# Routing weights on x^T instead of on the expert products: an eight-core MoE-attention layer

## The chip, the cores and the metric

One Trainium2 chip, 8 cores, one launch. Each core computes one of the eight sequences alone: 512 tokens of width 128. The metric is the device time of the slowest core in microseconds (us).

## What is computed

```python
def _L0_ffn_ref(hidden_states, sim_matrix, gates, q_proj, k_proj, v_proj, o_proj):
    rw = _gating(hidden_states, sim_matrix, gates)          # softmax over the active of 16 experts
    q = jnp.einsum('bte,bted->btd', rw, jnp.einsum('btc,ecd->bted', hidden_states, q_proj))
    # k and v in the same way; head dimension 64
    scores = jnp.einsum('bqd,bkd->bqk', q, k) * scale       # causal softmax, then attn = probs @ v
    mixed = attn[:, :, None, :] * rw[..., None]
    return jnp.einsum('bted,edc->btc', mixed, o_proj)
xn = _layernorm(x, axis=-1)
x = x + _L0_attn_ref(xn, ...) + _L0_ffn_ref(xn, ...)        # attn_ref: causal linear attention, 16 heads
```

The gate takes cosines of a token with the columns of `sim_matrix` minus a sigmoid. The linear attention (called LA below) works on elu(q)+1 and elu(k)+1 in chunks of 32 tokens.

## The kernel before

Everything of one core lies in SBUF, and each engine has its own list of steps, written out by hand; semaphores alone tie them together. The 512 tokens are 4 tiles of 128. Products that need fp32 accuracy are mostly made as three f16 matmuls of high and low halves (`product`, lines 1118 to 1120).

The core of the kernel is `y(i, p)`: for token tile i and pair p of experts one PSUM bank gets x_i times the q, k and v weights of both experts (3 matmuls of 384 columns); 32 such blocks stand in TensorE's list from `y(0, 0)` to `y(3, 7)`. A table, `READER`, says whether VectorE (line 897) or ScalarE (line 564, with GpSimd's adds, line 388) takes the bank, multiplies by the routing weight of each token and accumulates. A tile's q, k and v are complete after its eight blocks, so the softmax attention of tile 0 begins while tiles 2 and 3 are still multiplied: `soft_scores`, `probs_transpose`, `attend`, then `mix` (VectorE times the spread routing weights, line 943), ScalarE and GpSimd split `mixed` into halves (lines 586, 413), and `add_pairs` applies the output projection (line 1357; for tile 3 in fp32, line 1367). The steps of LA (`linear_scores` 1212, `chunk_states`, `la_before` 1261 and 1265, `la_within` 1277) stand between the blocks.

Ahead of the blocks come the layer norm, the transposes of x, the gate on VectorE (lines 780 to 833) and GpSimd's small powers (lines 362 to 372) and low halves of the weights (378). SP's queue loads inputs, moves 8 of the 16 blocks of `v_blocks` (324), stores the transposed routing weights to DRAM and reads them back spread over 64 partitions (334). `warm` matmuls (1130) keep TensorE active.

Of the kernel before, what the change touches and what calls it, by code (L numbers as in the profile page):

```python
# [19 lines left out]
READER = "VSSVSSVS", "VSVSVSVS", "VSVSVSVS", "VSVSVSVS"  # L20


def build(nc, x_in, gate_in, lin_in, w3_in, out_in, out):
# [13 lines left out]
    W3_PARTS = 4  # L37
    EP = E // W3_PARTS
    YB = 3
    adds = [r.count("S") - 1 for r in READER]  # L40
    TMP = 4
    PREFIX = CT - 1
    SCALE = float(HD) ** -0.5
    assert D == P and H * M == D and all(len(r) == PAIRS for r in READER)

    blocks = [(i, p) for i in range(NT) for p in range(PAIRS)]
    order = {"V": {}, "S": {}}
    for b in blocks:
        mine = order[READER[b[0]][b[1]]]
        mine[b] = len(mine)  # L50

    ctx = ExitStack()
    with ctx:
# [3 lines left out]
        def sem(name):  # L57
# [8 lines left out]
        cuts = [0, E, 2 * E, 2 * E + 2, 2 * E + 2 + P, 2 * E + 2 + P + C, 2 * E + 2 + P + C + S4]  # L66
        sim, gates, bqk, ident, past, place_mask = (gate_pack[:, a:b] for a, b in zip(cuts, cuts[1:]))
# [9 lines left out]
        half = sb("half", [P, NT])  # L77
        neg_half = sb("neg_half", [P, NT])
        ident_bf = sb("ident_bf", [P, P], BF16)
        future_bf = sb("future_bf", [P, P], BF16)  # L80


        w3_hi = sb("w3_hi", [P, E, W3], F16)
        w3_lo = sb("w3_lo", [P, E, W3], F16)
        lin_hi = sb("lin_hi", [P, 3 * D], F16)
        lin_lo = sb("lin_lo", [P, 3 * D], F16)
# [3 lines left out]
        sim_n = sb("sim_n", [E, 4])  # L90
        sim_diag = sb("sim_diag", [E, E])
        sim_unit = sb("sim_unit", [P, E])
        sim_hi = sb("sim_hi", [P, E], F16)
        sim_lo = sb("sim_lo", [P, E], F16)
# [5 lines left out]
        var_sum = sb("var_sum", [P, NT])  # L100
        dev_sum = sb("dev_sum", [P, NT])
        rstd = sb("rstd", [P, NT])
        nrm = sb("nrm", [P, 3, NT])
        xn = sb("xn", [P, NT, D])
        xt_hi = sb("xt_hi", [P, T], F16)
        xt_lo = sb("xt_lo", [P, T], F16)
        logits = sb("logits", [P, NT, E + 9])
        top8 = sb("top8", [P, NT, 8])
        top2 = sb("top2", [P, NT, 8])
        found2 = sb("found2", [P, NT, E + 9])  # L110
        gmax = sb("gmax", [P, 4, NT])
        gate_sb = sb("gate_sb", [P, 2, NT, E])
        gexp = sb("gexp", [P, NT, E])
        rw = sb("rw", [P, NT, E])
        rw_t = sb("rw_t", [E, T])
# [3 lines left out]
        acc_v = sb("acc_v", [P, NT, 2, W3])  # L119
        acc_s = sb("acc_s", [P, NT, 2, W3])  # L120
        sum_v = sb("sum_v", [P, NT, W3])
        sum_s = sb("sum_s", [P, NT, W3])
        y_tmp = sb("y_tmp", [P, TMP, 2, W3])
        qkv = sb("qkv", [P, NT, 3, 2, HD])


        elu_e = sb("elu_e", [P, 2, T])
# [4 lines left out]
        q_groups = sb("q_groups", [P, NC, G, C])  # L132
        k_tok_hi = sb("k_tok_hi", [P, NT, D], F16)
        k_tok_lo = sb("k_tok_lo", [P, NT, D], F16)
        v_hi = sb("v_hi", [P, NT, VW], F16)
        v_lo = sb("v_lo", [P, NT, VW], F16)
        v_ones = sb("v_ones", [P, NT, S4, G, M1])
        v_blocks = sb("v_blocks", [P, NT, CT, S4, G, M1])
        scores = sb("scores", [P, NT, CT, G, C])
# [13 lines left out]
        probs = sb("probs", [P, NT, T])  # L153
        probs_t = sb("probs_t", [P, NT, P])
        mixed = sb("mixed", [P, NT, PAIRS, P])
        mixed_hi = sb("mixed_hi", [P, NT - 1, PAIRS, P], F16)
        mixed_lo = sb("mixed_lo", [P, NT - 1, PAIRS, P], F16)
        eo_hi = sb("eo_hi", [P, PAIRS, D], F16)
        eo_lo = sb("eo_lo", [P, PAIRS, D], F16)
# [5 lines left out]

        y_ps = [ctx.enter_context(nc.psum_tensor(f"y_ps{n}", [P, 512], F32)) for n in range(YB)]
        out_ps = ctx.enter_context(nc.psum_tensor("out_ps", [P, 512], F32))
        a_ps, b_ps, c_ps, d_ps = g_ps = [ctx.enter_context(nc.psum_tensor(f"g_ps{n}", [P, 512], F32))
                                         for n in range(4)]

        def banks(i):

            return y_ps if i == NT - 1 else (c_ps, d_ps, b_ps)

        attn_ps = a_ps
        score_ps = (c_ps, d_ps, b_ps, a_ps)
        la_ps = (c_ps, d_ps)
        val_ps = b_ps
        wo_ps = d_ps

        def mixes(i):

            return 4 if i == NT - 1 else 2

        def out_place(i):

            return la_ps[0][:, 0:D] if i == NT - 1 else out_ps[:, i * D:(i + 1) * D]
# [8 lines left out]
        v_set = sem("v_set")  # L196
        sentinels_set = sem("sentinels_set")
        future_ready = sem("future_ready")
# [3 lines left out]
        sim_norm_read = sem("sim_norm_read")  # L202
        sim_root_ready = sem("sim_root_ready")
        sim_step = sem("sim_step")
        sim_hi_ready = sem("sim_hi_ready")
        sim_diag_ready = sem("sim_diag_ready")
        sim_inverse_ready = sem("sim_inverse_ready")
# [6 lines left out]
        var_sum_ready = sem("var_sum_ready")  # L214
        rstd_ready = sem("rstd_ready")
        dev_sum_ready = sem("dev_sum_ready")
        nrm_step = sem("nrm_step")
        xn_ready = sem("xn_ready")
        xt_ready = sem("xt_ready")
        xt_hi_ready = sem("xt_hi_ready")  # L220
        xt_lo_ready = sem("xt_lo_ready")
        lin_hi_ready = sem("lin_hi_ready")
        lin_lo_ready = sem("lin_lo_ready")
# [3 lines left out]
        logits_read = sem("logits_read")  # L227
        gate_step = sem("gate_step")
        gate_arg_ready = sem("gate_arg_ready")
        gate_exp_ready = sem("gate_exp_ready")  # L230
        rw_ready = sem("rw_ready")
        rw_tr_ready = sem("rw_tr_ready")
# [4 lines left out]
        y_ready = {"V": sem("y_ready_v"), "S": sem("y_ready_s")}  # L237
        y_read = {"V": sem("y_read_v"), "S": sem("y_read_s")}
        y_added = sem("y_added")
        sum_s_ready = sem("sum_s_ready")  # L240
        sum_v_ready = sem("sum_v_ready")
        qkv_ready = sem("qkv_ready")
# [7 lines left out]
        v_spread = sem("v_spread")  # L250
        groups_v = sem("groups_v")
        groups_s = sem("groups_s")
        places_v = sem("places_v")
        places_s = sem("places_s")
        k_tr_ready = sem("k_tr_ready")
        k_tok_hi_ready = sem("k_tok_hi_ready")
        k_tok_lo_ready = sem("k_tok_lo_ready")
        v_hi_ready = sem("v_hi_ready")
        v_lo_ready = sem("v_lo_ready")
# [86 lines left out]
        def _(pool):  # L346
# [34 lines left out]
            def y_add(i, n):  # L381
# [4 lines left out]
                if n:  # L386
                    pool.wait_ge(y_added, count)
# [1136 lines left out]
```

## Time and profile before

| | |
|---|---|
| time, median of 3 runs | 68.73 us (68.48 to 69.04) |
| span of the profiled execution, slowest core | 66.4 us |
| spans of the eight cores | 64.0 to 66.4 us |
| PE, DVE, ACT, POOL busy in that span | 56.6, 52.8, 38.3, 41.3 us |
| routing weights ready on that core | 18.2 us |
| first and last block of `y` that follow them | 19.1 to 47.0 us |

The span runs from the first to the last instruction of the core; it is what the rows below can show, and the time of a run is some 2.3 us more than it. PE is TensorE, PEld its weight loads, DVE VectorE, ACT ScalarE, POOL GpSimd. Rows of the time line are read by start: the step from one start to the next is what an instruction costs its engine, and its duration is what a consumer waits for.

### The profile page before, as it was taken

What the parts mean: (1) busy time and instruction counts of PE and PEld (TensorE: products, weight loads), DVE (VectorE), ACT (ScalarE), POOL (GpSimd) and SP (SyncE); (2) the same over time, 40 slices, a digit from 0 to 9 for tenths busy, and PEclk for the clock granted to TensorE, in tenths of its full rate; (3) what the DMA queues carried; (4) which work ended last, traced back from release to release, by engine and by line L of the source; (5) the groups of instructions that cost most, each with busy time, mean ns of one, the idle gap of its engine ahead of it and who ended that gap; (6) DMA issues with size and microseconds to landing.
All of it is one profiled execution on the core that took longest, in us unless ns stands there. A gap on an engine that the chain in (4) does not pass through costs nothing.

```text
span 66.4 us, 1604 instructions; the slowest of 8 cores (64.0 to 66.4 us)
## 1 busy us (share of the span) xinstructions
PE 56.6 (85%) x591; PEld 41.2 (62%) x591; DVE 52.8 (79%) x150; ACT 38.3 (58%) x93; POOL 41.3 (62%) x46
## 2 busy tenths in 40 slices
PE   4959999995059997995999999999968999999930
PEld 4947577362024573662956858667747689999920
DVE  2849659999889499999888999999839997818820
ACT  2410465829295779999972294898722795860000
POOL 6918919998014699879969967106696199093000
PEclk9999999999985699999999999999999999999999
DMA  0638999920000211000002699999500000000031
GB/s 0 188 76 193 279 276 326 398 82 0 0 0 11 33 27 17 0 0 0 6 19 64 74 122 212 238 228 222 112 10 0 0 10 0 0 0 0 10 118 39
DMA packets 4375, 5.63 MB, mean 85 GB/s; under 512 B 1408, under 2 KB 2560, under 8 KB 4368
## 3 DMA queue, kind: packets, MB, share of 16 engines
q1 hardware_dynamic: 4224, 5.43, 33.7%
q10 hardware_dynamic: 144, 0.10, 0.5%
q8 instruction: 5, 0.08, 0.5%
q14 instruction: 2, 0.02, 0.1%
HBM read 5.09 MB, written 0.29 MB: 81 GB/s over the span
## 4 chain that ended last, share of the span: by engine, by line
PE 27%; DMA 21%; DVE 14%; ACT 7%; issue 5%; SPq 4%; DVEq 0%
DMA rw_spread<-rw_rows 18%; PE out_ps L1357 6%; SPq L334 4%; PE g_ps L1343 3%; PE g_ps L1367 3%; PE y_ps L1118 2%; ACT y_tmp L564 2%; DMA rw_rows<-rw_t 2%; DVE top L806 2%; PE y_ps L1120 2%; PE y_ps L1119 2%; DVE acc_v L893 2%; DVE q_groups L850 2%; PE g_ps L1336 2%; ACT q_groups L518 2%
## 5 line engine op out<-in xcount | busy, mean ns | idle before, releaser
L388 POOL TENSOR_TENSOR acc_s<-acc_s,y_tmp 128x384 f32<-128x384 f32 x13 | 13.3, 1023 | 9.6 <-ACT y_tmp L564 9.2
L1118 PE MATMUL y_ps<-w_hi,xt_hi 128*128 128x384 f16 x32 | 11.2, 351 | 3.5 <-DVE acc_v L893 3.5
L564 ACT ACTIVATE y_tmp<-y_ps,rw 128x192 f32<-128x192 f32 x26 | 9.5, 420 | 4.6 <-PE y_ps L1120 4.5
L1120 PE MATMUL y_ps<-w_hi,xt_lo 128*128 128x384 f16 x32 | 11.2, 349 | 0.0
L1119 PE MATMUL y_ps<-w_lo,xt_hi 128*128 128x384 f16 x32 | 11.0, 345 | 0.0
L413 POOL TENSOR_TENSOR mixed_lo<-mixed,mixed_hi 128x512 f16<-128x512 f32 x6 | 6.9, 1160 | 3.8 <-ACT mixed_hi L586 3.8
L897 DVE SCALAR_TENSOR_TENSOR acc_v<-y_ps,rw,acc_v 128x192 f32<-128x192 f32 x22 | 8.0, 408 | 1.3 <-PE y_ps L1120 1.2
L1130 PE MATMUL y_ps<-warm_bf 128*32 128x128 bf16 x64 | 7.7, 307 | 0.9 <-POOL warm_bf L349 0.9
L1130 PEld LDWEIGHTS y_ps<-warm_bf 128*32 128x32 bf16 x64 | 6.3, 141 | 2.5 <-issue 1.6
L378 POOL TENSOR_TENSOR w_lo<-stage,w_hi 128x768 f16<-128x768 f32 x4 | 6.7, 1694 | 1.6 <-ACT w_hi L486 1.6
L1118 PEld LDWEIGHTS y_ps<-w_hi,xt_hi 128*128 128x128 f16 x32 | 3.3, 102 | 5.9 <-DVE acc_v L893 4.3
L943 DVE TENSOR_TENSOR mixed<-rw_spread,g_ps 128x512 f32<-128x512 f32 (+1 forms) x10 | 5.4, 573 | 1.8 <-DMA rw_spread<-rw_rows 1.3
L1212 PE MATMUL g_ps<-q_groups,k_places 128*128 128x128 f32 x32 | 4.2, 280 | 0.8 <-DVE k_places L844 0.8
L1120 PEld LDWEIGHTS y_ps<-w_hi,xt_lo 128*128 128x128 f16 x32 | 3.3, 103 | 2.5 <-issue 0.7
L1212 PEld LDWEIGHTS g_ps<-q_groups,k_places 128*128 128x128 f32 x32 | 3.9, 192 | 1.3 <-DVE k_places L844 1.2
L486 ACT ACTIVATE w_hi<-stage 128x768 f16<-128x768 f32 x4 | 3.4, 842 | 1.7 <-DMA stage<-w_in 1.7
L1119 PEld LDWEIGHTS y_ps<-w_lo,xt_hi 128*128 128x128 f16 x32 | 3.3, 105 | 1.5 <-issue 0.7
L1357 PE MATMUL out_ps<-eo_hi,mixed_hi 128*128 128x128 f16 x24 | 4.2, 219 | 0.0
L1357 PE MATMUL out_ps<-eo_hi,mixed_lo 128*128 128x128 f16 x24 | 4.2, 219 | 0.0
L1357 PE MATMUL out_ps<-eo_lo,mixed_hi 128*128 128x128 f16 x24 | 4.2, 219 | 0.0
L564 ACT ACTIVATE acc_s<-y_ps,rw 128x192 f32<-128x192 f32 x8 | 2.9, 417 | 1.5 <-DVE rw L833 1.3
L586 ACT ACTIVATE mixed_hi<-mixed 128x512 f16<-128x512 f32 x6 | 3.5, 626 | 0.2 <-DVE mixed L943 0.2
(183 smaller groups left out, 151.1 us busy)
## 6 DMA issues: line engine op xcount, KB each, us to landing
rw_spread<-rw_rows SPq DMA_DIRECT2D x4, 512.0 KB, 10.8
stage<-w_in SPq DMA_DIRECT2D x4, 384.0 KB, 8.1
out_pack<-out_pack_in SPq DMA_DIRECT2D x1, 776.0 KB, 10.4
x<-x_in SPq DMA_DIRECT2D x2, 128.0 KB, 3.6
lin_pack<-lin_pack_in SPq DMA_DIRECT2D x1, 256.0 KB, 5.8
out<-out_sb SPq DMA_DIRECT2D x1, 192.0 KB, 2.2
v_blocks<-v_ones SPq DMA_DIRECT2D x8, 18.0 KB, 1.9
gate_pack<-gate_pack_in ACTq DMA_DIRECT2D x1, 99.0 KB, 3.3
```

The lines of the kernel that those rows point to most:

```text
L378: g.tensor_tensor(w3_lo[:, part, :], stage[:, part, :], w3_hi[:, part, :], ALU.subtract)\
L388: g.tensor_tensor(acc_s[:, i, :, :], acc_s[:, i, :, :], y_tmp[:, count % TMP, :, :], ALU.add)\
L413: g.tensor_tensor(mixed_lo[:, i, pairs, :], mixed[:, i, pairs, :], mixed_hi[:, i, pairs, :], ALU.subtract).then_inc(mixed_lo_ready, 1)
L564: a_.activation(dst, bank[:, u * W3:(u + 1) * W3], ACT.Copy, scale=rw[:, i, 2 * p + u:2 * p + u + 1]).then_inc(y_read["S"], 1)
L897: v.scalar_tensor_tensor(out=acc_v[:, i, u, :], in0=y, scalar=weight_of, in1=acc_v[:, i, u, :], op0=ALU.mult, op1=ALU.add)\
L943: v.tensor_tensor(mixed[:, i, pairs, :], rw_spread[:, pairs, i * P:(i + 1) * P], attn_ps[:, 0:P].unsqueeze(1).broadcast_to([P, n, P]), ALU ...
L1118: t_.matmul(dst, lh, rh, start=True, stop=False)
L1119: t_.matmul(dst, lh, rl, start=False, stop=False)
L1120: last = t_.matmul(dst, ll, rh, start=False, stop=True)
L1130: t_.matmul(y_ps[0][0:C, 0:P], warm_bf[:, :], warm_bf[:, 0:1].broadcast_to([P, P]), start=True, stop=True)
L1212: last = t_.matmul(tile(score_ps[i], j), k_places[:, c, :, :].rearrange("p s t -> p (s t)"), q_groups[:, c, :, :].rearrange("p g t -> p (g ...
L1357: last = t_.matmul(out_place(i), lhs[:, i, p, :], rhs[:, p, :], start=(i == 0 and p == 0 and lhs is mixed_hi and rhs is eo_hi), stop=False ...
```

## The change

The routing weight moves from the result to the input. For expert e, `spread(e)` makes a bank that holds the weight of every token on all 128 partitions (a matmul of a one-hot `picks` with f16 halves of the weights), VectorE multiplies it by x^T (`weigh_x`), ScalarE casts the product to f16 (`xe_high`), GpSimd (`LOW` = P) or VectorE (V: experts 3, 7, 11 and 15, whose product stays in the PSUM bank) makes the low half, and TensorE sums all 16 experts in two PSUM banks: q^T and k^T together for all 512 tokens, v by tiles. There are only two banks for `spread`, so `spread(e + 2)` waits for the reader of bank e. q, k and v are complete for all tiles at once, after expert 15. The softmax scores, the projections, the gate's cosines and `add_pairs` become plain fp32 matmuls; the accumulators, q and k transposes and the halves of `mixed`, of k, of v and of the output weights fall away. LA's `linear_scores` and states become matmuls on groups of 32 rows or columns. The powers become one of 128x16, one of 128x4 and two of 128x2. SP now moves all 16 blocks of `v_blocks`. Gate intermediates go to PSUM instead of SBUF.

```diff
-READER = "VSSVSSVS", "VSVSVSVS", "VSVSVSVS", "VSVSVSVS"
+LOW = "PPPVPPPVPPPVPPPV"
...
-            def sim_root():
-                pool.wait_ge(sim_norm_read, 1)
-                g.tensor_tensor(sim_n[:, 1:2], sim_n[:, 0:1], half[0:E, 0:1], ALU.pow).then_inc(sim_root_ready, 1)
+            def sim_inverse():
+                pool.wait_ge(sim_sum_ready, 1)
+                g.tensor_tensor(sim_inv[:, :], sim_sum[:, :], neg_half[:, :], ALU.pow).then_inc(sim_inv_ready, 1)
...
+            def xe_low(e):
+                pool.wait_ge(xe_hi_ready, e + 1)
+                g.tensor_tensor(xe_lo[:, e, :], xe[:, e % RING, :], xe_hi[:, e, :], ALU.subtract).then_inc(xe_lo_ready["P"], 1)
...
+            def xe_high(e):
+                act.wait_ge(xe_ready, e + 1)
+                product = spread_ps[e % 2][:, :] if LOW[e] == "V" else xe[:, e % RING, :]
+                a_.activation(xe_hi[:, e, :], product, ACT.Copy).then_inc(xe_hi_ready, 1)
...
+            def weigh_x(e):
+                dve.wait_ge(spread_ready[e % 2], e // 2 + 1)
...
+                product = spread_ps[e % 2][:, :] if LOW[e] == "V" else xe[:, e % RING, :]
+                v.tensor_tensor(product, spread_ps[e % 2][:, :], xt[:, :], ALU.mult).then_inc(xe_ready, 1)
+            def xe_low(e):
+                dve.wait_ge(xe_hi_ready, e + 1)
+                v.tensor_tensor(xe_lo[:, e, :], spread_ps[e % 2][:, :], xe_hi[:, e, :], ALU.subtract)\
+                 .then_inc(xe_lo_ready["V"], 1)
...
-            def y(i, p):
-                product(y_ps[n % YB][:, 0:2 * W3], xt(i),
-                        tuple(w[:, cols, :].rearrange("p a b -> p (a b)") for w in (w3_hi, w3_lo)),
-                        y_ready[READER[i][p]])
+            def spread(e):
...
+                elif e > 1:
+                    if LOW[e - 2] == "V":
+                        pe.wait_ge(xe_lo_ready["V"], lows("V", e - 1))
+                    else:
+                        pe.wait_ge(xe_ready, e - 1)
+                t_.matmul(spread_ps[e % 2][:, :], picks[:, e, :], rw_rows_h[:, :], start=True, stop=True)\
+                  .then_inc(spread_ready[e % 2], 1)
+            def qk_high(e):
+                pe.wait_ge(xe_hi_ready, e + 1)
+                if e % EP == 0:
+                    pe.wait_ge(w3_lo_ready, e // EP + 1)
+                for n in range(2):
+                    t_.matmul(qk_ps[:, :], w3[:, e, n, 0:2 * HD], xe_hi[:, e, :], start=(e == 0 and n == 0), stop=False)
+            def qk_low(e):
+                pe.wait_ge(xe_lo_ready[engine], lows(engine, e + 1))
+                last = t_.matmul(qk_ps[:, :], w3[:, e, 0, 0:2 * HD], xe_lo[:, e, :], start=False, stop=(e == E - 1))
+            def v_high(e):
+                for i in range(NT):
+                    t_.matmul(tile(v_ps, i), tile(xe_hi[:, e, :], i), w3[:, e, :, 2 * HD:W3],
+                              start=(e == 0 and i == 0), stop=False, skip_group_check=True)
...
+                for c in range(NC):
+                    for n in range(G):
+                        rows = slice(C * n, C * n + C)
+                        last = t_.matmul(score_ps[n][:, c * C:(c + 1) * C],
+                                         k_places[rows, c, :, :].rearrange("p s t -> p (s t)"),
+                                         q_t[rows, c * C:(c + 1) * C], start=True, stop=True)
...
+                for p in pairs:
+                    last = t_.matmul(out_place(i), mixed[:, i, p, :], eo[:, p, :], start=(p == 0), stop=(p == PAIRS - 1),
+                                     skip_group_check=True)
...
+            project(2)
+            warm(40)
+            turn_halves()
```

GpSimd's list after its memsets, before: `rstd` is the layer norm's inverse deviation of two tiles, `sim_n` the 16 norms on one element each, `w_lo` the low halves of the expert weights.

```order
L362 TENSOR_TENSOR rstd<-var_eps,neg_half 128x2
L367 TENSOR_TENSOR sim_n<-sim_n,half 16x1
L362 TENSOR_TENSOR rstd<-var_eps,neg_half 128x2
L372 TENSOR_TENSOR dev_sum<-var_sum,half 128x4
L378 TENSOR_TENSOR w_lo<-stage,w_hi 128x768 x4
```

The same place now, up to the first low halves of weighted x:

```order
L337 TENSOR_TENSOR rstd<-var_eps,neg_half 128x2
L342 TENSOR_TENSOR sim_inv<-sim_sum,neg_half 128x16
L337 TENSOR_TENSOR rstd<-var_eps,neg_half 128x2
L347 TENSOR_TENSOR length_inv<-ratio,neg_half 128x4
L353 TENSOR_TENSOR w<-stage,w 128x4x192 x4
L359 TENSOR_TENSOR xe_lo<-xe,xe_hi 128x512 x5
```

A power of 16 elements per partition now stands ahead of the second `rstd`, where one of a single element stood.

TensorE's list late among the blocks before; `gate_pack` is the identity of a transpose, `q_halves` and `k_high` the halves of a tile's q and k:

```order
L1118 MATMUL y_ps<-w_hi,xt_hi 128x384
L1119 MATMUL y_ps<-w_lo,xt_hi 128x384
L1120 MATMUL y_ps<-w_hi,xt_lo 128x384
L1326 MATMUL g_ps<-k_high,q_halves 128x256
L1326 MATMUL g_ps<-k_low,q_halves 128x256
L1328 MATMUL g_ps<-future_bf,ident_bf 128x128
L1313 MATMUL g_ps<-gate_pack,qkv 128x128
L1306 MATMUL g_ps<-gate_pack,qkv 128x128
L1336 MATMUL g_ps<-gate_pack,probs 128x128
```

The list now, one round of an expert with a piece of LA ahead of it (989: `qk_high`, 1004: `v_high`, 980: `spread`, 995 and 1010: the low halves of the expert before):

```order
L1072 MATMUL b_ps<-carry,q_t 128x144
L1076 MATMUL b_ps<-prefix,q_t 32x144 x3
L1087 MATMUL b_ps<-v_blocks,scores 32x36 x16
L989 MATMUL qk_ps<-xe_hi,w 128x512 x2
L1004 MATMUL v_ps<-w,xe_hi 128x128 x4
L980 MATMUL r_ps<-rw_rows_h,picks 128x512
L995 MATMUL qk_ps<-xe_lo,w 128x512
L1010 MATMUL v_ps<-w,xe_lo 128x64 x4
```

The softmax steps are gone from between the blocks; LA stays there.

TensorE's last rows before that hold the end of the softmax attention:

```order
L1336 MATMUL g_ps<-gate_pack,probs 128x128 x4
L1297 MATMUL g_ps<-out_pack,val_t 128x128 x4
L1343 MATMUL g_ps<-probs_t,qkv 128x128 x4
L1357 MATMUL out_ps<-eo_hi,mixed_hi 128x128
L1357 MATMUL out_ps<-eo_lo,mixed_hi 128x128
L1357 MATMUL out_ps<-eo_hi,mixed_lo 128x128
```

Behind the last expert now stand all scores (1118), transposes (1130), value products (1141) and output projections (1153); the last part of them:

```order
L1141 MATMUL b_ps<-probs_t,v_tok 128x128 x2
L1130 MATMUL qk_ps<-gate_pack,probs 128x128 x3
L1153 MATMUL c_ps<-out_pack,mixed 128x128 x4
L1141 MATMUL a_ps<-probs_t,v_tok 128x128 x3
L1153 MATMUL c_ps<-out_pack,mixed 128x128 x4
L1130 MATMUL v_ps<-gate_pack,probs 128x128 x4
L1153 MATMUL c_ps<-out_pack,mixed 128x128 x4
L1141 MATMUL b_ps<-probs_t,v_tok 128x128 x4
L1153 MATMUL c_ps<-out_pack,mixed 128x128 x12
L1153 MATMUL d_ps<-out_pack,mixed 128x128 x8
```

Each output projection is one fp32 matmul where three f16 ones stood.

## Rows read from the trace of the kernel before

**Rows 1.** The page: span, and busy time of each engine.

```profile
span 66.4 us, 1604 instructions; the slowest of 8 cores (64.0 to 66.4 us)
...
PE 56.6 (85%) x591; PEld 41.2 (62%) x591; DVE 52.8 (79%) x150; ACT 38.3 (58%) x93; POOL 41.3 (62%) x46
```

**Rows 2.** Chain of work that ended last, by time: start us, us, what.

```profile
14.92 1.54 DVE top L806
...
17.94 0.24 DVE rw L833
...
37.05 12.12 DMA rw_spread<-rw_rows
...
63.74 0.35 DVE out_sb L988
```

**Rows 3.** Time line of TensorE: start, duration, instructions; idle before in brackets.

```profile
11.32 0.59 PE L1118 MATMUL g_ps<-xt_hi,lin_hi 128*128 128x512 f16 x1
11.71 0.63 PE L1119 MATMUL g_ps<-xt_lo,lin_hi 128*128 128x512 f16 x1
...
13.47 0.38 PE L1118 MATMUL g_ps<-xt_hi,lin_hi 128*128 128x512 f16 x1
13.68 0.38 PE L1119 MATMUL g_ps<-xt_lo,lin_hi 128*128 128x512 f16 x1
...
14.12 0.22 PE L1118 MATMUL g_ps<-lin_hi,xt_hi 128*128 128x128 f16 x1
14.17 0.22 PE L1119 MATMUL g_ps<-lin_lo,xt_hi 128*128 128x128 f16 x1
...
19.07 0.34 PE L1118 MATMUL y_ps<-w_hi,xt_hi 128*128 128x384 f16 x1 [3.15 <-DVE acc_v L893]
...
46.68 0.33 PE L1120 MATMUL y_ps<-w_hi,xt_lo 128*128 128x384 f16 x1
```

**Rows 4.** Windows of 1 us: busy us by engine, then granted clock (PEclk), DMA.

```profile
21.00:22.00 1.00, 1.00 (x5) 0.50 (x4) 0.86 (x2) 0.77 (x3) 0.31 (x1) 0.50 0.23 36
```

**Rows 5.** Time line of GpSimd: the powers and the weights' low halves.

```profile
6.49 0.71 POOL L362 TENSOR_TENSOR rstd<-var_eps,neg_half 128x2 f32<-128x2 f32 x1
7.17 1.00 POOL L372 TENSOR_TENSOR dev_sum<-var_sum,half 128x4 f32<-128x4 f32 x1
9.76 6.66 POOL L378 TENSOR_TENSOR w_lo<-stage,w_hi 128x768 f16<-128x768 f32 x4 [1.59 <-ACT w_hi L486]
```

**Rows 6.** Groups by line and shape: count | busy us, mean ns of one | idle before.

```profile
L943 DVE TENSOR_TENSOR mixed<-rw_spread,g_ps 128x512 f32<-128x512 f32 x6 | 4.0, 676 | 1.6 <-DMA rw_spread<-rw_rows 1.3 <-PE g_ps L1343 0.3
L586 ACT ACTIVATE mixed_hi<-mixed 128x512 f16<-128x512 f32 x6 | 3.5, 626 | 0.2 <-DVE mixed L943 0.2
L413 POOL TENSOR_TENSOR mixed_lo<-mixed,mixed_hi 128x512 f16<-128x512 f32 x6 | 6.9, 1160 | 3.8 <-ACT mixed_hi L586 3.8
L486 ACT ACTIVATE w_hi<-stage 128x768 f16<-128x768 f32 x4 | 3.4, 842 | 1.7 <-DMA stage<-w_in 1.7
L1212 PEld LDWEIGHTS g_ps<-q_groups,k_places 128*128 128x128 f32 x32 | 3.9, 192 | 1.3 <-DVE k_places L844 1.2
L1277 PEld LDWEIGHTS g_ps<-v_blocks,scores 128*32 128x32 f32 x128 | 2.2, 109 | 0.2 <-issue 0.2
```

**Rows 7.** Time line of TensorE, LA and the end.

```profile
47.32 0.33 PE L1265 MATMUL g_ps<-prefix,q_t 128*32 128x144 f32 x3
...
47.59 0.46 PE L1277 MATMUL g_ps<-v_blocks,scores 128*32 128x36 f32 x28
47.99 0.52 PE L1261 MATMUL g_ps<-carry,q_t 128*128 128x144 f32 x2
...
58.51 1.06 PE L1297 MATMUL g_ps<-out_pack,val_t 128*128 128x128 f32 x8
59.40 1.12 PE L1343 MATMUL g_ps<-probs_t,qkv 128*128 128x128 f32 x8
...
61.70 2.00 PE L1367 MATMUL g_ps<-out_pack,mixed 128*128 128x128 f32 x16
```

More of the change, by code:

```diff
@@ L37, in build, with lows @@
     W3_PARTS = 4
+    RING = 4
     EP = E // W3_PARTS
-    YB = 3
-    adds = [r.count("S") - 1 for r in READER]
-    TMP = 4
     PREFIX = CT - 1
     SCALE = float(HD) ** -0.5
[L44 to L50, printed above, removed]
+    LOW_EPS = NORM_EPS * NORM_EPS
+    assert D == P and H * M == D and len(LOW) == E
+    def lows(engine, e):
+        return LOW[:e].count(engine)
     ctx = ExitStack()
@@ L321, in _ @@
             sp.wait_ge(v_set, 2)
-            for s in range(S4 // 2):
+            for s in range(S4):
                 for j in range(CT):
@@ new lines, in project, with turn_halves, weights_transpose @@
+                last.then_inc(proj_ready, 1)
+            def turn_halves():
+                pe.wait_ge(rw_step, 3)
+                pe.wait_ge(ident_h_ready, 1)
+                for i in range(NT):
+                    last = t_.matmul(tile(r1_ps, i), rw_halves[:, i, :], ident_h[:, :], start=True, stop=True)
+                last.then_inc(halves_turned, 1)
+            def weights_transpose():
+                pe.wait_ge(rw_ready, 1)
+                for i in range(NT):
+                    last = t_.transpose(v_ps[0:E, i * P:(i + 1) * P], rw[:, i, :], ident)
+                last.then_inc(rw_tr_ready, 1)
@@ new lines, in _ @@
+            spread(3)
+            qk_low(0)
+            v_low(0)
+            tile_states()
+            chunk_states()
+            qk_high(2)
+            v_high(2)
+            spread(4)
+            qk_low(1)
+            v_low(1)
+            qk_high(3)
+            v_high(3)
+            spread(5)
+            qk_low(2)
+            v_low(2)
+            qk_high(4)
+            v_high(4)
+            spread(6)
+            qk_low(3)
+            v_low(3)
+            qk_high(5)
+            v_high(5)
@@ new lines, in _ @@
+            spread(7)
+            qk_low(4)
+            v_low(4)
+            linear_scores()
+            qk_high(6)
+            v_high(6)
+            spread(8)
+            qk_low(5)
+            v_low(5)
+            qk_high(7)
+            v_high(7)
+            spread(9)
+            qk_low(6)
+            v_low(6)
+            qk_high(8)
+            v_high(8)
+            spread(10)
+            qk_low(7)
+            v_low(7)
+            qk_high(9)
+            v_high(9)
+            spread(11)
@@ new lines, in _ @@
+            spread(14)
+            qk_low(11)
+            v_low(11)
+            la_before(3)
+            la_within(3)
+            qk_high(13)
+            v_high(13)
+            spread(15)
+            qk_low(12)
+            v_low(12)
+            qk_high(14)
+            v_high(14)
+            qk_low(13)
+            v_low(13)
+            val_transpose()
+            qk_high(15)
+            v_high(15)
+            qk_low(14)
+            v_low(14)
+            project_values()
+            qk_low(15)
```

1089 lines of the change are left out of this document (410 added, 679 removed).

## The prediction

> **What bounds the kernel now.** I read the page's busy times first: TensorE is the busiest with 56.6 of 66.4 us [rows 1], but an average does not tell which stage it limits. The chain of work that ended last gives the stages: until 18.2 us it is the gate on VectorE, from then mostly TensorE, with a long transfer (12.12 us) that lands at 49.2, and the last output at 64.1 [rows 2]. TensorE's time line gives their bounds: after 3.15 us of idleness the blocks of `y` run from 19.1 to 47.0 us, with the softmax attention of the early tiles among them [rows 3], and the end runs until 63.7 [rows 7]. So before there are three stages: 19 us of start, 28 us of blocks in which LA and half of the softmax are hidden, 17 us of end, and 2.3 us for the last output and its store (64.1 to 66.4).
>
> **Prices.** One 512-column f16 matmul takes 0.215 us, one of 128 columns 0.056 [rows 3]; 64 columns I put at 0.03. Fp32 shows as two records of 0.111 us for 128 columns (8 records from 58.51 to 59.40), so 0.223 us a matmul [rows 7]; a transpose is one record, 0.11. Results can be read some 0.17 us after the next matmul has started (0.38 against 0.215). A 512-wide VectorE operation takes 0.68 us, a ScalarE cast 0.63, a low half on GpSimd 1.16 [rows 6]; their engines take the next one about 0.08 us earlier.
>
> **A, the start.** GpSimd's powers cost 0.71 us for two elements per partition and 1.00 for four [rows 5], so 0.145 per element on a base of 0.42: 16 elements come to 2.7 us (bounds: 1.0, if width costs nothing beyond four, and 2.7). That power stands ahead of the second `rstd`, which ended at 7.2 [rows 5], and puts it at 9.4; two normalisations, two transposes and the copy of x^T bring x^T to 11.0, the gate's four small matmuls to 11.3. Behind them TensorE has three fp32 projections (each four times 0.223, 0.89) and 40 `warm` matmuls (0.056 each, 2.2), then `turn_halves`, which starts the spreading. At the lower clock level (1.2 GHz) all of it doubles: in this trace the first projection at 11.32 still took 0.39 us per 512 columns, at 13.47 it was 0.215 [rows 3]. All at the full level gives 16.2 us, all at half 21.0; I take one projection at half, as in the nearest row, 17.1. Then `turn_halves` and its cast (0.4 + 0.63) and `spread(0)` with its latency (0.38): the first `weigh_x` at **18.5**. The weights themselves are earlier: ScalarE's three casts (0.84 each [rows 6]) and two elu passes before the gate's exponential end it near 15, six small VectorE steps make 16.2. VectorE no longer stalls there: the 1.54 us of line 806 lie across a run of GpSimd's four `w_lo` [rows 2, 5], though its operands are eight numbers per partition. The Trainium skill, "SBUF — State Buffer", section "Who interferes with whom", says that a VectorE instruction with two SBUF inputs is shut out by a GpSimd instruction that reads SBUF; the trace agrees, and the new gate keeps one operand in PSUM. By rule and row alike the gate saves at least this stall of some 1.4 us; I count none of it, because TensorE's 17.1 ends later than the weights' 16.2.
>
> **B, sixteen experts.** Each costs TensorE two `qk_high` (0.43), `v_high` (0.22), `qk_low` (0.215), `v_low` (0.12), and fourteen more a `spread` of 0.215: 18.8 us. The 32 blocks before cost 3 x 0.162 each, 15.6. The multiplications are as many; the spreading is the difference. LA adds:
> - `tile_states` and `chunk_states`, 60 matmuls of 120 records on column groups: `la_within` shows 28 such records in 0.40 us (47.59 to 47.99), 0.0143 each [rows 7]: 1.7.
> - `linear_scores`, 64 matmuls, 128 records, each with a weight load of 128 fp32 columns on a group of 32 rows. No row has that. The loads show 192 ns for 128 fp32 columns and 109 for 32 [rows 6], so 83 ns for 96 columns, about 0.107 us per load of 128. Lower bound: the 0.0143 of the column groups, 1.8 us; upper: loads one behind the other, 13.7. I take loads of four row groups side by side, 0.027 each, 3.4, nearest to the column groups, whose loads (0.027 for 32 columns, by the same slope) also go closer than one behind the other. The Trainium skill, "TensorEngine Tiling (Array Packing)", section "Key Properties", says that different tiles can load weights and multiply in parallel, which would also give 3.4.
> - `la_before` and `la_within` as before, 0.67 for tile 0 (47.32 to 47.99) and 1.1 with a carry [rows 7]: 4.0. Value transposes and their projection: 0.44 + 0.89 = 1.3.
>
> Work in B: 18.8 + 1.7 + 3.4 + 4.0 + 1.3 = 29.2. TensorE's list is strict, so waits add. I followed the lists step by step: `spread(5)` and `spread(9)` each wait 0.45 us for VectorE's low half of experts 3 and 7 (`weigh_x` of the next expert stands ahead of it, then ScalarE's cast); `qk_high(5)` waits 0.65, because a 864-wide `mask_prefix` (some 1.0 us) stands ahead of `weigh_x(5)`; `la_before(0)` 1.25 for four mask operations that share VectorE with `weigh_x`; the second product and the value transposes 0.5. Together 3.3; B is 32.5. GpSimd is no bound: three lows of 1.16 in four experts is 0.9 us an expert against TensorE's 1.8. The 16 block moves on SP and the spread's 12.12 us [rows 2] begin near 19 and land well before the end stage asks for them: covered.
>
> **C, the end.** Nothing of the softmax can start before expert 15. First a latency path: copies of q and k (0.7), `join_v` ahead of the row maxima on VectorE (to 1.65), two maxima (2.3), two exponentials with their sums (3.0), scores and maximum of tile 2 (4.05), its exponential (4.85), the copy of tile 1's transposed probabilities (5.25), `attend(1)` (5.7). TensorE works 3.4 of these 5.7 us. From there TensorE always has work: 7 transposes (0.8), 7 fp32 value products (1.6), 32 fp32 output projections (32 x 0.23 = 7.4; 16 records of that kind took 2.00 [rows 7]): 9.8. Then 0.15 + 0.35 for the output and 2.3 for the store: 18.3.
>
> **Sum.** 18.5, then 1.35 (first product and cast) + 32.5 + 0.2 + 18.3 = **70.8 us of span** against 66.4. The whole is 4.4 longer; on the median of 68.73 that is **73.1 us**, 6% slower. What falls away (VectorE's 30 and ScalarE's 34 scaling operations, GpSimd's adds and lows) lies on engines that B does not wait for.
>
> **Rivals.**
> 1. **TensorE runs B without waiting, not slower.** Place: between `spread(e)` and `qk_high(e)`. If the product and cast of an expert always stay ahead and the scores cost their lower bound, B is 29.2 - 1.6 = 27.6 and the span 65.9: 68.2 us. It decides from B below 28.3. For it: engines beside TensorE are busy less than TensorE. Against: only two spread banks, and LA's masks on the same VectorE.
> 2. **Weight loads of the scores in series.** B grows by 10.3: 83 us. For it: every fp32 load of 128 columns in the trace takes 192 ns. Against: column groups overlap.
> 3. **Lower clock in two more stretches.** After the 3.15 us idle the granted clock fell to 0.50 [rows 3, 4], and every microsecond of matmuls at that level does half a microsecond's work. The change has two thin stretches, before `qk_high(0)` and in C's latency path; some 3 us at half behind each would lose 1.5 twice: 3.0 us more, 76.1. Against: in both TensorE has some work.
>
> **Chances.** Forecast (70 to 76) 0.57; rival 1 0.24, split between faster 0.14 and same 0.10; rival 2 0.09; rival 3 0.10. About 1% is what a measurement of this kernel can tell from no change. Slower by over 1%: 0.57 + 0.09 + 0.10 = 0.76. The range leaves out rival 2 and the best part of rival 1, and holds rival 3: 68.0 to 78.0.
>
> **What would show it.** A: `sim_inv` near 2.7 us and the first `weigh_x` at 18 to 19. B: expert rounds of 1.2 us where nothing waits, `linear_scores` near 3.4 us, last `v_low` about 34 us behind the first `weigh_x`. C: 16 us from there to the last output, TensorE without gaps in its last 10. The forecast is wrong if TensorE's expert rounds close up (B under 29), or if the end takes less than 14.

## The result and the profile after

The changed kernel takes **80.44 us** (median of 4 runs, 79.90 to 82.33) against 68.61 us for the kernel before on the same chip: 1.172 times as long, with a 95% interval of 1.163 to 1.181. The forecast of 73.1 us and its range (68.0 to 78.0) are both below that. The profiled run (82.33 us, spans of 74.5 to 79.2 us) was in the chip's slower state and is left out of the ratio; in the other three runs the slowest core has a span of 77.9 or 78.0 us at a mean granted clock of about 0.93, as most cores have in the profile.

The page of the changed kernel, core 6; the lines that answer to [rows 1], and three of the 40-slice lines (busy tenths of TensorE, its granted clock and the DMA engines, some 2 us a digit):

```profile
span 79.2 us, 1994 instructions; the slowest of 8 cores (74.5 to 79.2 us)
...
PE 66.4 (84%) x848; PEld 49.5 (62%) x848; DVE 39.1 (49%) x106; ACT 29.8 (38%) x55; POOL 31.2 (39%) x33
...
PE   5955299999959978999795972997968999999980
...
PEclk9999965569999999999999999999999555699998
DMA  0959995000001211111086998400000000000013
```

TensorE is now busy 10 us longer and every other engine less. The clock's line has two notches, from 10.5 to 17.3 and from 61.7 to 68.5 us, and TensorE's own line has a hole near 48 us while the DMA engines are nearly full.

Start of the span, GpSimd and then TensorE (they answer to [rows 5] and [rows 3]):

```profile
5.49 2.90 POOL L342 TENSOR_TENSOR sim_inv<-sim_sum,neg_half 128x16 f32<-128x16 f32 x1
8.36 0.70 POOL L337 TENSOR_TENSOR rstd<-var_eps,neg_half 128x2 f32<-128x2 f32 x1
```
```profile
9.91 1.67 PE L939 MATMUL v_ps<-sim_unit,xt 128*128 128x16 f32 x8
11.42 2.05 PE L948 MATMUL c_ps<-xt,lin_pack 128*128 128x512 f32 x2
13.27 1.91 PE L948 MATMUL d_ps<-xt,lin_pack 128*128 128x512 f32 x2
14.97 1.92 PE L951 MATMUL a_ps<-lin_pack,xt 128*128 128x128 f32 x8
16.82 2.70 PE L920 MATMUL qk_ps<-warm_bf 128*32 128x128 bf16 x40
...
22.82 0.39 PE L989 MATMUL qk_ps<-xe_hi,w 128*128 128x512 f16 x1 [0.80 <-ACT xe_hi L454]
```

By starts, the three projections cost 1.85, 1.70 and 1.85 us, twice the 0.89 of the full level: on this core all three ran at half, not one. `qk_high(0)` starts at 22.82, where the forecast had 19.85.

The same core among the experts; TensorE, first a wait, then `linear_scores`, then the wait of `la_before(0)`, then a stall that has no releaser:

```profile
28.95 0.39 PE L980 MATMUL r_ps<-rw_rows_h,picks 128*128 128x512 f16 x1 [0.40 <-DVE xe_lo L715]
...
32.48 0.29 PE L1030 MATMUL c_ps<-q_t,k_places 32*128 32x32 f32 x1
...
32.61 0.27 PE L1030 MATMUL c_ps<-q_t,k_places 32*128 32x32 f32 x1
...
42.77 0.33 PE L1076 MATMUL b_ps<-prefix,q_t 128*32 128x144 f32 x3 [0.95 <-DVE scores L721]
...
49.01 0.20 PE L1010 MATMUL v_ps<-w,xe_lo 128*128 128x64 f16 x1 [1.90 <-issue]
```

And the end: TensorE of core 6, then of core 5, which kept the full level (they answer to [rows 7]):

```profile
62.75 2.07 PE L1118 MATMUL r_ps<-k_sb,q_sb 64*128 64x512 f32 x2
...
66.44 1.92 PE L1153 MATMUL c_ps<-out_pack,mixed 128*128 128x128 f32 x8
```
```profile
60.60 1.12 PE L1118 MATMUL r_ps<-k_sb,q_sb 64*128 64x512 f32 x2
...
62.73 1.05 PE L1153 MATMUL c_ps<-out_pack,mixed 128*128 128x128 f32 x8
```

Three windows of core 2 (granted clock in the third column from the end). The second and third show the lower level in a part of the stretch; the 1.00 of the first says nothing up to 15.9 us, where the clock's record of that core begins:

```profile
11.00:17.00 6.00, 6.00 (x23) 3.81 (x23) 2.39 (x19) 4.40 (x8) 3.76 (x3) 1.00 0.40 154
35.00:39.00 4.00, 4.00 (x53) 2.61 (x50) 1.29 (x2) 0.63 (x1) 0.09 (x1) 0.67 0.13 23
60.00:67.00 7.00, 7.00 (x26) 4.80 (x25) 3.87 (x7) 2.33 (x8) 0.00 (x0) 0.52 0.00 0
```

Six of the eight cores (0 to 4 and 7) have a stretch near 35 to 40 us at the lower level, six (all but 5 and 7) one near 60 to 67 us; cores 6 and 7 have the stall (1.90 and 0.83 us). Every core loses something, not all the same: cores 1, 2 and 4 have both of the later stretches and no stall, spans of 77.8 to 78.1 us, and by span and clock are like the slowest core of the other three runs; the stall puts core 6 another 1.1 us above them.

### The profile page after: what moved, and what is told of

Read it like the earlier page. It is cut to its first block, busy times and chain, and to the rows that moved or that the text cites. A ratio compares the mean times of both kernels' runs of the same rounds, so it can differ in the third digit from the quotient of the medians.

```text
span 79.2 us, 1994 instructions; the slowest of 8 cores (74.5 to 79.2 us)
## 1 busy us (share of the span) xinstructions
PE 66.4 (84%) x848; PEld 49.5 (62%) x848; DVE 39.1 (49%) x106; ACT 29.8 (38%) x55; POOL 31.2 (39%) x33
## 4 chain that ended last, share of the span: by engine, by line
PE 64%; DVE 13%; issue 7%; DMA 5%; POOL 5%; ACT 4%; SPq 1%
PE c_ps L1153 8%; PE qk_ps L989 7%; DMA x<-x_in 5%; PE qk_ps L920 4%; PE c_ps L1030 4%; POOL sim_inv L342 4%; PE r_ps L1118 4%; PE r_ps L980 3%; PE v_ps L1004 3%; DVE xe L711 3%; DVE scores L721 3%; PE b_ps L1141 2%; PE c_ps L948 2%; PE d_ps L1153 2%; PE a_ps L951 2%
## 5 line engine op out<-in xcount | busy, mean ns | idle before, releaser
L359 POOL TENSOR_TENSOR xe_lo<-xe,xe_hi 128x512 f16<-128x512 f32 x12 | 13.9, 1160 | 18.3 <-ACT xe_hi L454 18.3
L711 DVE TENSOR_TENSOR xe<-r_ps,xt 128x512 f32<-128x512 f32 x12 | 8.2, 688 | 15.7 <-PE r_ps L980 15.7
L454 ACT ACTIVATE xe_hi<-xe 128x512 f16<-128x512 f32 x12 | 7.5, 630 | 17.2 <-DVE xe L711 17.2
L989 PE MATMUL qk_ps<-xe_hi,w 128*128 128x512 f16 x32 | 9.6, 382 | 1.1 <-ACT xe_hi L454 1.1
L920 PE MATMUL qk_ps<-warm_bf 128*32 128x128 bf16 x94 | 7.9, 250 | 0.9 <-POOL warm_bf L324 0.9
L920 PEld LDWEIGHTS qk_ps<-warm_bf 128*32 128x32 bf16 x94 | 6.9, 114 | 1.6 <-POOL warm_bf L324 0.9
L353 POOL TENSOR_TENSOR w<-stage,w 128x768 f16<-128x768 f32 x4 | 6.5, 1640 | 3.0 <-ACT w L418 3.0
L1153 PE MATMUL c_ps<-out_pack,mixed 128*128 128x128 f32 x48 | 6.9, 299 | 0.0
L1153 PEld LDWEIGHTS c_ps<-out_pack,mixed 128*128 128x128 f32 x48 | 6.5, 216 | 0.0
L1004 PE MATMUL v_ps<-w,xe_hi 128*128 128x128 f16 x64 | 6.2, 219 | 0.0
```

The lines of the kernel that those rows point to most:

```text
L353: g.tensor_tensor(w3[:, part, 1, :], stage[:, part, :], w3[:, part, 0, :], ALU.subtract)\
L359: g.tensor_tensor(xe_lo[:, e, :], xe[:, e % RING, :], xe_hi[:, e, :], ALU.subtract).then_inc(xe_lo_ready["P"], 1)
L454: a_.activation(xe_hi[:, e, :], product, ACT.Copy).then_inc(xe_hi_ready, 1)
L711: v.tensor_tensor(product, spread_ps[e % 2][:, :], xt[:, :], ALU.mult).then_inc(xe_ready, 1)
L920: t_.matmul(qk_ps[0:C, 0:P], warm_bf[:, :], warm_bf[:, 0:1].broadcast_to([P, P]), start=True, stop=True)
L989: t_.matmul(qk_ps[:, :], w3[:, e, n, 0:2 * HD], xe_hi[:, e, :], start=(e == 0 and n == 0), stop=False)
```

## The experiments

All are timed beside the kernel before on their chip (medians 68.7 to 69.1 us); the times are medians of all runs of a kernel, with the lowest and the highest. The first eight are edits of the changed kernel, the last four build on the eighth.

**1. GpSimd's order** (`e1_order`): the power of 16 behind the second `rstd`.

```diff
-            sim_inverse()
             inverse_deviation(1)
+            sim_inverse()
```

> The changed kernel, with GpSimd's second 128x2 power ahead of the one of 128x16. Theory (A's start is late by the power of 16, 2.90 us in the trace of the changed kernel, that stands ahead of the second rstd at 8.36): the rstd ends near 6.2 instead of 9.06, x^T is copied near 8.2 instead of 10.7, and the gate's four small matmuls wait for the power of 16, which now ends 0.7 later, near 9.1, and two steps behind it: the first of them near 9.6 instead of 10.4. The first weigh_x moves from 21.4 to about 20.4, the time by -1.0 us. Rival (the start is bound by something else, as the weights' loads or the clock): within 0.4 us of the changed kernel.

Measured 80.52 us (79.41 to 83.53), 1.161 [1.139, 1.182]: no change. Core 2:

```profile
5.98 0.80 POOL L337 TENSOR_TENSOR rstd<-var_eps,neg_half 128x2 f32<-128x2 f32 x1 [0.53 <-DVE var_eps L562]
6.76 2.90 POOL L342 TENSOR_TENSOR sim_inv<-sim_sum,neg_half 128x16 f32<-128x16 f32 x1
```

x^T comes early, but the gate's matmuls then wait for `sim_inv`, which ends at 9.66: both powers are needed, and their order saves 0.2 us on this core (the first of these matmuls starts at 9.92 instead of 10.61 us, but x had come 0.46 us later to core 2 of the changed kernel). My theory missed.

**2. Fewer warm matmuls** (`e2_warm4`): `warm(40)` behind the projections becomes `warm(4)`.

> The changed kernel with 4 instead of 40 warm matmuls behind the projections. Theory (the 40 cost 2.70 us at 16.82 and the routing weights are there at 17.2, so TensorE comes to turn_halves late by its own filling): turn_halves starts near 17.5 instead of 19.46, the first weigh_x near 19.4 instead of 21.4, and 1.9 us of it reach the end: -1.9 us. Rival (the filling keeps the clock up): the granted clock behind the first weigh_x falls to 0.50 for some 3 us, and 1.5 of the 1.9 us are given back: -0.4 us.

Measured 82.92 us (81.52 to 84.00): longer, by neither theory. `qk_high(0)` does start earlier, at 20.8 to 21.7 us on the eight cores, and no core shows the lower level behind it before 33 us. But now every core has a stall, of 0.99 to 4.11 us; the longest, on core 2:

```profile
51.49 0.26 PE L1087 MATMUL a_ps<-v_blocks,scores 128*32 128x36 f32 x5 [4.11 <-issue]
```

In the changed kernel it stood at `v_low` (line 1010) with 598 recorded matmuls ahead of it (cores 6 and 7); with 36 warm matmuls fewer it stands at a later step, `la_within`, again with 598 ahead, on all eight cores. It sits at a place in TensorE's instruction stream, not at a step. That pointed to the transfers of instructions, which the DMA rows list as a queue of their own.

**3. Warm matmuls ahead of x^T** (`e3_startwarm`): `warm(6)` ahead of `x_transpose(2)` becomes `warm(28)`.

> The changed kernel with 28 instead of 6 warm matmuls ahead of the third x transpose, which fill TensorE's idle time from 7.2 to 9.5 us. Theory (the gate's four matmuls, the three fp32 projections and part of the 40 warm matmuls ran at the lower clock level, 1.7 to 1.85 us a projection, because TensorE had been idle before them): the projections take 0.86 to 0.89 each, the first weigh_x comes about 2.5 us earlier, and the time falls by 2.5 us. Rival (an fp32 projection of 512 columns costs 1.7 us at any level): the projections keep their 1.7 to 1.85 and the time stays within 0.4 us.

Measured 78.95 us (76.95 to 82.62). Core 3:

```profile
11.16 1.10 PE L948 MATMUL c_ps<-xt,lin_pack 128*128 128x512 f32 x2
12.10 1.02 PE L948 MATMUL d_ps<-xt,lin_pack 128*128 128x512 f32 x2
12.96 1.05 PE L951 MATMUL a_ps<-lin_pack,xt 128*128 128x128 f32 x8
```

Where the filling took, on six cores, a projection costs 0.86 to 0.94 us and `qk_high(0)` starts at 19.7 to 20.3 us. The theory holds for the projections; the time fell by 1.5 us and not 2.5, and its range overlaps that of the changed kernel, so the rows show this gain and the time does not. Cores 2 and 6 still ran one projection at the lower level and another partly, core 1 had both later stretches at that level, and core 0 had a stall of 2.47 us, now with 725 matmuls ahead. Core 3, with no stretch at the lower level before 72 us and no stall, has a span of 71.0 us; the forecast's sum was 70.8.

**4. Warm matmuls in the end's latency path** (`e4_tailwarm`).

```diff
             v_low(15)
+            warm_end(12)
             soft_scores(0)
             soft_scores(1)
+            warm_end(5)
```

> The changed kernel with 12 warm matmuls of 128 columns behind v_low(15) and 5 behind soft_scores(1), which fill TensorE's idle time while ScalarE and VectorE copy q and k and make the first row maxima. Theory (the end ran at the lower level from 62.7 to 66.5 on six of the eight cores because TensorE was thinly busy in the latency path before): all cores stay at 1.00, the transposes and value products take about 1.1 us per group of eight records instead of 1.9 to 2.1, and the time falls by 2.6 us. Rival (that level comes from something else, as a limit on power at the end of the blocks): the same cores fall to 0.50 and the time stays within 0.5 us, or grows by up to 0.5 us by the filling.

Measured 78.16 us (76.70 to 78.96). The window from 60 to 67 us of core 1, which was at the lower level from 60.5 to 67.4 us in the changed kernel:

```profile
60.00:67.00 7.00, 7.00 (x51) 5.49 (x49) 5.17 (x10) 3.04 (x10) 0.00 (x0) 1.00 0.00 0
```

On all eight cores the last output now starts 16.2 us behind `qk_low(15)`, where it was 19.1 on six: 2.9 us on these cores, with 1.3 us of useless matmuls added. The theory holds, and the time fell by 2.3 us for the 2.6 expected.

**5. Both fillings** (`f1_clock`).

> The changed kernel with both fillings: 28 warm matmuls ahead of the third x transpose, 12 and 5 in the latency path of the end. Theory (the two stretches at the lower level are the terms that the prediction lacked, and they add): projections at 0.86 to 0.94 us, the end 16.2 us from the last low half of the scores to the last output, cores without a stall at a span of 71 to 72 us as in the first filling's best cores (71.0), others up to 2.5 us more where a stall in TensorE's list falls; the time 73.5 to 76. Rival (one filling already took what both can): 77 to 79 us, as either alone.

Measured 78.40 us (78.02 to 79.77): the rival's number, but not for its reason. Both fillings took (the end is 16.2 us on all cores, the projections ran at the full level on five). The three cores without a stall have 72.4 to 72.7 us of span; the other five have one, of 0.65 to 2.29 us, at a later place of the stream, with 725 matmuls ahead. Core 5:

```profile
54.18 0.59 PE L994 MATMUL qk_ps<-xe_hi,w 128*128 128x512 f16 x2 [2.29 <-issue]
```

**6. The spread transfer in pieces** (`f2_warm4_pieces`): kernel 2 with the store of the weights and the four `rw_spread` transfers issued early, between the block moves, instead of behind all 16.

```diff
+            spread_piece(0, 0)
             sp.wait_ge(v_ready, 1)
             sp.wait_ge(v_set, 2)
             for s in range(S4):
                 for j in range(CT):
+                    if s * CT + j == 5:
+                        spread_piece(0, 1)
+                    if s * CT + j == 10:
+                        spread_piece(1, 0)
                     sp.dma_start(v_blocks[...], v_ones[...]).then_inc(v_moved, 16)
+            spread_piece(1, 1)
```

> The kernel with 4 warm matmuls behind the projections, in which all eight cores showed a stall of 1.0 to 4.1 us without a releaser at 49.5 to 51.5 us, with one more edit: the four transfers of the spread routing weights are issued one by one from about 22 us on, between the 16 block moves, instead of all together from 36 us on. Theory (the stall is TensorE waiting for its next piece of instructions, a transfer of its own queue that comes at 46 to 48 us, late among the packets of the spread transfer that fill the 16 DMA engines from 37 to 49 us): that instruction packet comes before 42 us, no stall of over 0.5 us is left, and the cores' spans fall from 77.1 to 79.7 to about 74.5 to 77; the time falls by 2.5 to 4 us to 79 or less. Rival (the stall has another cause, as a limit of TensorE's own): stalls of 1 to 4 us at the same instruction, and the time stays within 1 us of 82.9.

Measured 78.80 us (78.06 to 79.27) against 82.92, and no stall on any core. DMA rows of core 2 (queue, kind: packets, MB, share of 16 engines' time), kernel 2 from 44 to 48 us, then from 48 to 52:

```profile
q1 hardware_dynamic: 464, 0.89, 104.1%
```
```profile
q1 hardware_dynamic: 118, 0.21, 27.7%
q8 instruction: 1, 0.02, 2.2%
```

and this kernel from 44 to 48 us:

```profile
q8 instruction: 1, 0.02, 1.4%
```

With the spread transfer on the engines this instruction packet starts at 46.5 to 48.8 us on the eight cores and has landed at 47.9 to 50.2; without it, it starts at 41.6 to 44.8 (later than the expected 42). In kernel 2 TensorE goes on 1.3 to 1.6 us behind the landing on all eight cores; in the changed kernel 1.6 and 1.7 us on cores 6 and 7, whose packets start last (46.1 and 45.0 us, on the others by 44.0). TensorE comes to this place at 46 to 48 us. The stall is a late instruction transfer.

**7. Fillings and pieces together** (`f3_clock_pieces`).

> Both fillings and the transfers of the spread routing weights issued one by one. Theory (three things outside the forecast's sum explain the difference to 73.1 us: the level in the start, 2.6 us; the level in the end, 3.0 us; the stall on one or two of the eight cores, 0.8 to 2.5 us): no stall, all cores at spans of 70.7 to 72.5, the time 73 to 75. Rival (something else makes the slowest core late): some core stays above 74.5, the time above 76.5.

Measured 75.89 us (75.23 to 76.91), 1.106 [1.086, 1.127]: no stall, all ends at 16.2 us, spans of 71.7 to 73.7. That is 0.9 us over the expected 73 to 75; what is left is the level near 33 to 38 us on six cores, and a late or slow first projection on some.

**8. LA's values in the latency path** (`f4_values`): pieces and the start's filling, and in place of the end's:

```diff
             v_low(15)
+            val_transpose()
             soft_scores(0)
             soft_scores(1)
+            project_values()
```

> As the one before, but the end's latency path is filled with work instead of warm matmuls: the transposes of LA's values stand behind v_low(15) and their projection behind soft_scores(1), the residual's addition behind the mixes of tile 2. Theory (1.35 us of work and a wait of 0.4 leave the part where TensorE is the bound and cost 0.3 to 0.5 in the latency path): 1.0 to 1.5 us faster than with the fillings, 72 to 73.5 us, if the end stays at 1.00. Rival (the thin stretch that is left lowers the clock again): the end takes 19 instead of 16.2 us on most cores, and the time is 1.5 us longer.

Measured 74.78 us (74.24 to 79.08): 1.1 us less than kernel 7 by the medians (the ranges overlap), and not down to 73.5. The two steps are taken from behind `v_low(13)` and `v_low(14)`, and the end takes 16.55 us on all cores with 1.35 us of work more in it: useful work keeps the level as well as filling does. Core 2 had a stall of 0.70 us, with 470 matmuls ahead, so the pieces do not rule it out.

**9. The scores in four pieces** (`g1_split`): `linear_scores` cut into four parts behind `v_low(4)` to `v_low(7)`, LA's steps two experts later and VectorE's order moved to suit.

> As the kernel with the value projection in the end's latency path, but linear_scores is cut into four pieces behind the low halves of experts 4 to 7 and LA's steps stand two experts later. Theory (the 3.6 us of matmuls on 32 rows are what the lower level behind them, from about 34 to 38 us on six of eight cores, follows; it costs about 1.0 us there; and la_before(0) waits 0.95 us only because the masks follow at once): no core shows the lower level between 32 and 42 us, la_before(0) waits under 0.3 us, the stretch from the first qk_high to the last low half falls from 31.1 to 33 us on the eight cores to 29.5 to 30.5, the time by 1.5 to 2.5 us to 72.3 to 73.3. Rival (that level comes whenever a given time has passed since the loop's start, whatever runs): six cores still show it, and only the wait's 0.95 us is saved.

Measured 73.70 us (73.12 to 75.67). Core 4 from 34 to 40 us, ahead of the edit and with it:

```profile
34.00:40.00 6.00, 6.00 (x33) 3.09 (x32) 3.19 (x6) 1.26 (x2) 1.65 (x2) 0.55 0.47 93
```
```profile
34.00:40.00 6.00, 6.00 (x102) 4.36 (x101) 3.47 (x6) 1.41 (x3) 3.65 (x4) 1.00 0.41 97
```

No core shows the lower level there any more, nor in the three kernels built on this one, though TensorE was without a pause in both windows; that speaks against the rival. Whether the cut or the later LA steps did it was not tried apart. The time fell by 1.1 us, not 1.5 to 2.5: the stretch from the first `qk_high` to `qk_low(15)` is 31.2 us, as on the best core before (31.1), not 29.5 to 30.5: the wait of `la_before(0)` went to `spread(13)`, 0.93 us for VectorE's low half of expert 11, which the masks now delay.

**10. More filling at the start** (`g2_start`): `warm(44)` ahead of the third transpose, `warm(32)` behind the projections.

> The same with 44 instead of 28 warm matmuls ahead of the third x transpose and 32 instead of 40 behind the projections. Theory (half of the cores still ran the first projection or two at the lower level, because TensorE was idle for 1.05 us ahead of that transpose): all cores have projections of 0.86 to 0.94 us and the first qk_high by 19.8 us instead of 19.9 to 22.1; the time is 1 to 1.5 us less than without it. Rival (the level of the start does not follow that last microsecond): the same four or five cores late by 1.3 us, and the time lower by at most 0.5.

Measured 73.06 us (72.87 to 73.17), 1.065 [1.059, 1.071]: less by 0.64 us, not 1 to 1.5, since only two cores, not half of them, had the slow projection in kernel 9. Every core now has projections of 0.94 us and 1.00 until 68.5 us, and the runs differ by 0.3 us instead of 2.6. The first `qk_high` starts at 19.1 to 21.2 us, not by 19.8 throughout: on core 5 the normalised x is ready 1 us later than on core 3, and the 44 matmuls, which take 3.86 us there instead of 2.71, end another 1 us behind it. Two rows of the list of cores:

```profile
core 3: 69.2 us, clock 0.998
...
core 5: 71.3 us, clock 1.000
```

**11 and 12. Low halves by GpSimd** (`h1_low_pool`: all 16; `h2_low_pool_v15`: all but expert 15).

```diff
-LOW = "PPPVPPPVPPPVPPPV"
+LOW = "PPPPPPPPPPPPPPPV"
```

> The version in which every stretch ran at 1.00 and no stall was left (73.06 us), with the low halves of experts 3, 7, 11 and 15 given to GpSimd like the others. Theory (a low half that VectorE takes from the PSUM bank keeps that bank, so spread(e + 2) waits for it: 0.40 and 0.93 us at two of the three places, and with the cast that follows; GpSimd has 1.1 to 2.5 us of idle time ahead of its low halves): both waits go, at the end qk_low(15) waits 0.5 us more for GpSimd's 1.16 us instead of VectorE's 0.69; together -0.5 to -1.0 us. Rival (GpSimd's low halves, 1.16 us each, come too late for qk_low, as VectorE's share was needed): waits ahead of qk_low(3), (7) and (11) of 0.5 us or more, the time the same or longer by up to 1.5 us.

> The same with only experts 3, 7 and 11 moved to GpSimd and 15 left on VectorE. Theory: -0.9 to -1.3 us, since nothing waits for bank 15 % 2 after the last spread, and the end keeps VectorE's shorter step. Rival: as the one before, the same or up to 1.5 us longer.

Measured 71.52 us (71.31 to 72.24) and 71.36 us (71.22 to 71.48), the second 1.040 [1.029, 1.050]. TensorE waits in kernel 10 and then in 12, core 4:

```profile
25.53 0.39 PE L986 MATMUL r_ps<-rw_rows_h,picks 128*128 128x512 f16 x1 [0.40 <-DVE xe_lo L721]
...
41.56 0.39 PE L986 MATMUL r_ps<-rw_rows_h,picks 128*128 128x512 f16 x1 [0.93 <-DVE xe_lo L721]
```
```profile
27.24 0.60 PE L995 MATMUL qk_ps<-xe_hi,w 128*128 128x512 f16 x2 [0.19 <-ACT xe_hi L463]
...
39.31 0.61 PE L995 MATMUL qk_ps<-xe_hi,w 128*128 128x512 f16 x2 [0.16 <-ACT xe_hi L463]
```

Low halves that stay in the spread's PSUM bank cost 1.7 us, more than the 0.9 to 1.3 expected: by starts, counted from `qk_high(0)`, kernel 12 is 0.56 us ahead behind `spread(5)`, 0.60 behind `qk_high(5)`, and 1.66 behind `spread(13)`, so each wait is worth some 0.15 us more than its row shows. GpSimd had the room. The expected 0.5 us for expert 15 did not show (0.16 between the two).

No version came below the kernel before.

## Why the prediction was wrong, step by step

| stage (us) | forecast | core 6 | core 2 | core 3 of experiment 3 |
|---|---|---|---|---|
| start to `qk_high(0)` | 19.85 | 22.82 | 22.56 | 19.72 |
| experts | 32.5 | 35.2 | 34.1 | 33.1 |
| rest to the end of the span | 18.5 | 21.2 | 21.2 | 18.2 |
| span | 70.8 | 79.2 | 77.9 | 71.0 |

**The start.** The power of 16 was 2.90 us (2.7), the second `rstd` ended at 9.06 (9.4). The step that failed is "I take one projection at half, as in the nearest row": all three ran at half, +1.8 us, and the warm matmuls with them in part, +0.4. The nearest row had f16 projections behind a long run of `warm` matmuls; here TensorE had been idle for 2.31 us ahead of the transposes. Two smaller terms were too small: "the gate's four small matmuls 0.3" (1.1 us at the full level in experiment 3; each is two records with a weight load of 128 fp32 columns), and the small work between `turn_halves` and `spread(0)`, 0.5 us. On core 3 of experiment 3 these are offset by x^T, which came earlier than forecast, and by projections that all ran at the full level, so that its 19.72 us beside the forecast's 19.85 is luck. On core 2 the granted clock reads 1.00 for 11 to 17 us while its first two projections cost the same 1.85 and 1.70 us as on core 6, where it reads 0.50: no level is on record there before 15.9 us, and the duration is the safer witness. The Trainium skill, "TensorE: Matmul & The Clock Gate", Part 1, says that the throttled level is the default and activity releases it; the durations of both cores agree with that.

The gate itself went as read: with GpSimd's `w` running from 11.30 on, no step of VectorE's gate has a stall like the 1.54 us before [rows 2], the longest being 0.42 us for four instructions. That agrees with the page "SBUF — State Buffer" of the Trainium skill, section "Who interferes with whom", which the forecast drew on.

**The experts.** Work and waits came close: 33.1 us where nothing disturbed, against 32.5; the score quartets start 0.11 us apart (32.61, 32.72 and so on), 0.028 a record where 0.027 was taken, so rival 2 (loads in series) fell, and the side-by-side loading of the page "TensorEngine Tiling (Array Packing)" of the Trainium skill, section "Key Properties", is seen. Each wait was at or below its term (0.40 for 0.45 twice, 0.30 for 0.65, 0.95 for 1.25). Two costs had no term at all: the stall (1.9 us on core 6, shown by experiments 2 and 6 to be an instruction transfer behind the 2 MB of `rw_spread`), and a lower level behind `linear_scores` (1.0 us on six cores, gone in experiment 9). The second is in the typical time, as on core 2; the first is on two cores only in that profile, and came to five and eight cores in experiments 5 and 2. "Covered" was said of the spread transfer because it lands in time; its price was what it delays. Rival 1 (no waits, not slower) needed B under 28.3 us; even in experiment 12, without LA's values in it, it is 29.8.

**The end.** 16.1 us from `qk_low(15)` to the last output on core 5 (15.8 from the last `v_low`, forecast 16), but 19.1 on six of eight cores. This was rival 3, which got 0.10 with the words "in both TensorE has some work". It had some, and the level fell all the same, for 6.8 us where the rival had 3, so this one stretch cost the 3.0 us that it gave to two; its other half, in front of `qk_high(0)`, did not happen.

**The sum.** It followed one core through its list. The time is that of the slowest of eight, and each of these costs falls on some cores and not on others. A loss that hits most cores by itself is nearly certain to be in the maximum, so rival 3 needed several times its chance, and the range an upper end above 80. With three causes removed (the levels of the start and the end, the stall) the time was 75.9 us; with LA's values moved into the end as well 74.8, and with the scores cut 73.7. The 73.1 of experiment 10 is not the forecast come true: that kernel has work moved and a start that the forecast did not have.

## What to carry to other kernels

Price a thin stretch of TensorE at both clock levels and put independent work there: 1.3 us of filling in the end's latency path bought 2.9 us on six of eight cores, and real work there kept the level as well. Spread large transfers out in time even if nobody waits for their data, since here the instruction transfer came late behind them. On several cores forecast the maximum: costs that fall on single cores by chance belong in the likeliest case.

## What the runs showed of the hardware that was not expected

- TensorE's stream of 848 matmuls and as many loads is fetched in pieces of some 0.02 MB while it runs. A piece took 0.9 to 2.3 us in the changed kernel's DMA rows, and where a transfer of 2 MB filled the engines TensorE stood still for up to 4.1 us. All stalls of over 0.3 us stand with 470, 598 or 725 recorded matmuls ahead, 128 and 127 apart, so an edit of the program moves the step that they hit: with 36 warm matmuls taken away all eight cores had one, and the median was 2.5 us longer.
- Matmuls on 32 rows, four groups side by side and without a pause for 3.6 us, were followed by the lower level on six of eight cores; the same matmuls in four parts, with LA's steps later, were not.
- Two `warm` runs (44 ahead of the third transpose, 32 behind the projections), the spread transfer in pieces, real work in the latency path and cut scores together made the eight cores more alike: spans of 69.2 to 71.3 us, where they had been 74.5 to 79.2.

What in a core's state decides whether its level falls in a given stretch stays open; no run was made on it.
